# Self-attention of a decoder and of a later block rebuilt around dense projections

### What is the reference?

```python
for l in range(N_LAYERS):
    h = rmsnorm(x, n1[l])
    qkv = h @ Wqkv[l].T + bqkv[l]
    q, k, v = jnp.split(qkv, 3, axis=-1)
    q = apply_rope(split_heads(q, H), cos, sin)   # x*cos + concat(-x2, x1)*sin
    k = apply_rope(split_heads(k, H), cos, sin)
    o = merge_heads(sdpa(q, k, split_heads(v, H), causal_bias)) @ Wo[l].T + bo[l]
    x = x + o
    ...   # cross-attention to 64 context rows, then a gated feed-forward net
# sdpa: softmax(q @ k.T * hd**-0.5 + bias) @ v
...
# later block: x + attention(layernorm(x)) with the same sizes, no mask, no turn
```

### What does the change do?

Both self-attention stages get a function of their own, and the old one is left to the other stages. The projections are dense: 128 features, which are eight heads in place of four slots, come out of one pair of matmuls. The rotary turn is made by GpSimd from a copy whose halves are exchanged by DMA, and GpSimd also makes the three bf16 parts. The high parts go by DMA into a tile of their own for the maxima, which are matmul-ed two heads at a time. The causal mask of the maxima is added by VectorE in the same instruction that reduces them, and the mask of the weights is a GpSimd select that writes zeros above the diagonal after the exponential. Denominators go by DMA to 32 partitions, are inverted there, and come back spread over 128 partitions through DRAM, and GpSimd applies them. The gate and up weights of the decoder's feed-forward net no longer have room beside the rows, and are loaded during the third norm.

```diff
--- before.py
+++ after.py
+def wide_plan(G, steps, diag):
+    n = len(steps)
+    lead = [("p", 0, x, h) for x in "kq" for h in range(NH)]
+    lead += [("swap", 0, x) for x in "kq"] + [("v", 0, i) for i in range(TB // 2)]
+    chain = lambda m: [("c", m, x, h, k) for ks in (range(4), range(4, 7)) for x in "kq" for h in range(NH) for k in ks]
+    lead += chain(0)[0:16] + [("hi", 0)] + chain(0)[16:] + [("stack", 0), ("hi", 1)]
+    lead += [("m", 0, x, a) for x in range(len(diag)) if diag[x][0] < 4 for a in range(2)] + [("split", 0, 0), ("t", 0, 0), ("shift", 0, 0)]
...
+        if g == 0:
+            spread([("m", 0, x, a) for x in range(len(diag)) if diag[x][0] >= 4 for a in range(2)]
+                   + [("split", 0, 1), ("t", 0, 1), ("shift", 0, 1)], 0, 2 * sum(h == 0 for h, _, _ in steps))
+        if g + 1 < G:
+            slots[0 if g else 1].append(("stack", g + 1))
+        if g % 2 == 0 and m + 1 < G // 2:
+            spread([("p", m + 1, x, h) for x in "kq" for h in range(NH)] + [("swap", m + 1, x) for x in "kq"], 0, 6)
+            spread(chain(m + 1), 4, 2 * n - 4)
+        if g % 2 == 1 and g + 1 < G:
+            slots[0].append(("hi", g + 1))
+            slots[2].append(("hi", g + 2))
+        if g % 4 == 2 and g + 2 < G:
+            spread([("v", g // 4 + 1, i) for i in range(TB // 2)], 8, 8)
+        if g % 4 == 0 and g:
+            spread([("y", g // 4 - 1, i) for i in range(TB // 2)], 18, 6)
+        if g + 1 < G:
+            first = 0 if g else 2 * sum(h == 0 for h, _, _ in steps)
+            spread([("m", g + 1, x, a) for x in range(len(diag)) for a in range(2)], first, int(0.94 * (2 * n - first)))
+            slots[2 * n - 1] += [("split", g + 1, 0), ("t", g + 1, 0), ("shift", g + 1, 0)]
...
+            plan += late
+            if late and late[-1][0] == "o":
+                _, gg, hh = late[-1]
+                plan.append(("den", gg, hh))
+                waiting += [(5, ("r", gg, hh)), (5, ("store", gg, hh)), (8, ("bcast", gg, hh)), (11, ("z", gg, hh))]
+            late = [("PV", g, s)]
+            if s == n - 1 or steps[s + 1][0] != h:
+                late.append(("o", g, h))
...
+def wide_attention(nc, tag, T, K, rope, tokens, w, causal, scale, out_rows, loads=()):
+    G = B * HEADS // 4
...
+                if what == "p":
+                    m, x, h = job[1:]
+                    take(pe, job)
+                    for c in range(C):
+                        ins = pe.matmul(bank(job)[:, :], w[x][:, c, (m % 2) * P:(m % 2 + 1) * P],
+                                        tokens(m // 2)[:, c, halves(h)], start=c == 0, stop=c == C - 1)
+                    give(ins, job)
+                elif what == "v":
...
+                elif what == "m":
+                    i, p, cols, _ = pieces[job[2]]
+                    if job[2] == 0 and job[3] == 0:
+                        pe.wait_ge(hi_in[g % 2], 16 * 8 * (g // 2 + 1))
+                    for u in range(2):
+                        take(pe, job + (u,))
+                    for u in range(2):
+                        rows = slice(32 * (2 * job[3] + u), 32 * (2 * job[3] + u) + HD)
+                        ins = pe.matmul(bank(job + (u,))[:, 0:cols], T.hi[rows, g % 2, 0, i * P:(i + 1) * P],
+                                        T.hi[rows, g % 2, 1, p * HALF:p * HALF + cols], start=True, stop=True)
+                        give(ins, job + (u,))
+                elif what == "t":
+                    i0, i1 = span(*job[1:])
+                    take(pe, job)
+                    pe.wait_ge(s["shift_made"], splits[job[1:]])
+                    give(pe.matmul(bank(job)[0:12 * (i1 - i0), 0:P], T.shift12[:, 0:12 * (i1 - i0)], K.ident_bf,
+                                   start=True, stop=True), job)
+                elif what == "S":
+                    st, a = job[2:]
+                    h, i, c0 = steps[st]
+                    if st == 0 and a == 0:
+                        pe.wait_ge(stacked[g % 2], 16 * 12 * (g // 2 + 1))
+                        pe.wait_ge(s["cleared"], 3)
+                    if a == 0 and i == 0 and h < shift_parts(g):
+                        sem, count = shift_in(g, h)
+                        pe.wait_ge(sem, count)
+                    unit = 2 * (g * n_steps + st) + a
+                    if unit >= 2:
+                        pe.wait_ge(s["exp_done"], unit - 1)
+                    for u in range(2):
+                        j = 2 * a + u
+                        ins = pe.matmul(T.scores[:, unit % 2, u, c0:HALF], T.stack_k[0:ROWS, g % 2, j, i * P:(i + 1) * P],
+                                        T.stack_q[0:ROWS, g % 2, j, h * HALF + c0:(h + 1) * HALF], start=True, stop=True)
+                    ins.then_inc(s["scores_full"], 1)
+                elif what == "PV":
+                    st = job[2]
+                    h, i, c0 = steps[st]
+                    n = g * n_steps + st
+                    pe.wait_ge(s["exp_done"], 2 * n + 2)
+                    if (g, st, 1) in masks:
+                        pe.wait_ge(s["masked"], masks[(g, st, 1)])
...
+        @block.scalar
+        def _(act):
+            for job in plan:
+                what, g = job[0], job[1]
+                if what == "p":
+                    m, x, h = job[1:]
+                    arrived(act, job)
+                    if m:
+                        act.wait_ge(s["chain"], links[("c", m - 1, x, h, 6)] + 1)
+                    release(act.activation(T.raw[:, X[x], halves(h)], bank(job)[:, :], ACT.Identity,
+                                           bias=w[x + "_bias"][:, m % 2:m % 2 + 1]), job)
...
+                elif what == "m":
+                    i, p, cols, diag = pieces[job[2]]
+                    if g and job[2] == 0 and job[3] == 0:
+                        dve.wait_ge(s["shift_made"], splits[(g - 1, shift_parts(g - 1) - 1)])
+                    for u in range(2):
+                        j = 2 * job[3] + u
+                        to = T.maxima_wide[:, p, j, i:i + 1]
+                        arrived(dve, job + (u,))
+                        if diag:
+                            ins = dve.tensor_tensor_reduce(bank(job + (u,))[:, 0:cols], bank(job + (u,))[:, 0:cols],
+                                                           K.mask_wide[:, HALF - cols:HALF], -1.0, 3e38, ALU.add, ALU.min, to)
+                        else:
+                            ins = dve.tensor_reduce(to, bank(job + (u,))[:, 0:cols], AX.X, ALU.max, negate=True)
+                        release(ins, job + (u,))
+                elif what == "split":
...
+                    two = max(i0, 4) if causal else i0
+                    if two < i1:
+                        both = T.maxima_wide[:, 0, :, two:i1]
+                        t.add(dve.tensor_tensor(both, both, T.maxima_wide[:, 1, :, two:i1], ALU.min)); t.wait()
+                    t.add(dve.tensor_copy(at(0), rest)); t.wait()
+                    t.add(dve.tensor_tensor(rest, rest, at(0), ALU.subtract)); t.wait()
+                    t.add(dve.tensor_copy(at(1), rest)); t.wait()
+                    t.add(dve.tensor_tensor(rest, rest, at(1), ALU.subtract)); t.wait()
+                    dve.tensor_copy(at(2), rest).then_inc(s["shift_made"], 1)
+                elif what == "r":
+                    h = job[2]
+                    dve.wait_ge(den_in[h], 16 * (g + 1))
+                    if g:
+                        dve.wait_ge(stored[h], 16 * g)
+                    dve.reciprocal(T.inverse[:, h, :], T.den[:, h, :]).then_inc(s["inverse"], 1)
...
+                if what == "c":
+                    m, x, h, k = job[1:]
+                    raw, sw = T.raw[:, X[x], halves(h)], T.sw[:, X[x], halves(h)]
+                    hi, mid, low = (T.parts[:, X[x], part, halves(h)] for part in range(3))
+                    if k == first_op:
+                        consumed(pool, ("p", m, x, h))
+                    else:
+                        pool.wait_ge(s["chain"], links[job[0:4] + (k - 1,)] + 1)
+                    if k == 0:
+                        pool.wait_ge(swapped[x], 16 * 4 * (m + 1))
+                    if k == 3 and m:
+                        for par in range(2):
+                            pool.wait_ge(stacked[par], 16 * 12 * m)
+                            pool.wait_ge(hi_in[par], 16 * 8 * m)
+                    if k == 0:
+                        ins = pool.tensor_tensor(raw, raw, K.cos[:, halves(h)], ALU.mult)
+                    elif k == 1:
+                        ins = pool.tensor_tensor(sw, sw, K.sin[:, halves(h)], ALU.mult)
+                    elif k == 2:
+                        ins = pool.tensor_tensor(raw, raw, sw, ALU.add)
+                    elif k == 3:
+                        ins = pool.tensor_copy(hi, raw)
+                    elif k == 4:
+                        ins = pool.tensor_tensor(raw, raw, hi, ALU.subtract)
+                    elif k == 5:
+                        ins = pool.tensor_copy(mid, raw)
+                    else:
```

(140 more changed lines are left out.)

404 lines of the change are left out of this document (240 added, 164 removed).

### What does the profiler show before the change?

One profiled execution on the slowest core, in us unless ns is written; L12 is line 12 of the kernel. 1 busy time (PEld: TensorE's weight loads), 2 busy tenths in 40 slices (PEclk: granted clock), 3 DMA queues, 4 the chain that ended last, 5 costly groups with the idle time before them and its releaser, 6 DMA issues. The chain is left out here.

```text
span 6172.5 us, 62250 instructions
## 1 busy us (share of the span) xinstructions
PE 5174.9 (84%) x22788; PEld 2617.3 (42%) x22790; DVE 2541.5 (41%) x5632; ACT 1788.1 (29%) x2773; POOL 434.9 (7%) x450
## 2 busy tenths in 40 slices
PE   1589989989988889998988998889488799978688
PEld 0334345543444553444554343455254323235344
DVE  1555522245542225553223554221446576622223
ACT  0133432124333212333311334321011154533110
POOL 0110000011100001010001100000000100000000
PEclk9689889989988898998988898889789799989656
DMA  1111100011100001110001111000100110000000
GB/s 35 66 23 29 24 7 1 18 39 25 24 19 7 18 1 49 25 24 16 1 18 32 26 27 22 7 1 18 43 0 0 28 29 22 22 15 1 34 0 14
DMA packets 79962, 125.07 MB, mean 20 GB/s; under 512 B 35701, under 2 KB 41605, under 8 KB 75237
## 3 DMA queue, kind: packets, MB, share of 16 engines
q1 hardware_dynamic: 75332, 113.31, 7.0%
q10 hardware_dynamic: 4322, 7.74, 0.4%
HBM read 50.73 MB, written 4.19 MB: 9 GB/s over the span
## 5 line engine op out<-in xcount | busy, mean ns | idle before, releaser
L464 ACT ACTIVATE dec_probs<-scores 128x1024 f32<-128x1024 f32 (+3 forms) x832 | 671.4, 825 | 1432.7 <-PE scores L354 594.7
L548 DVE TENSOR_REDUCE dec_maxima<-ring 128x1 f32<-128x512 f32 (+3 forms) x1536 | 787.0, 553 | 246.5 <-PE ring L312 151.9
L351 PE MATMUL scores<-dec_stack_q,dec_stack_k 99*128 99x512 bf16 (+3 forms) x1536 | 445.5, 360 | 61.1 <-DMA dec_stack_q<-dec_shift_rows 36.5
L309 PE MATMUL ring<-dec_parts 32*128 32x512 bf16 (+3 forms) x1536 | 473.9, 367 | 14.7 <-ACT dec_parts L426 10.2
L775 PE MATMUL scores<-normed_T,main_rows 128*128 128x512 f32 x1024 | 442.4, 592 | 5.8 <-PEq L81 5.8
L270 PE MATMUL ring<-normed_T,dec_w_slots 128*128 128x512 f32 x768 | 376.2, 622 | 9.6 <-PEq L81 6.1
L381 PE MATMUL heads_ps<-dec_probs,dec_values 128*17 128x512 f32 (+3 forms) x3072 | 378.2, 568 | 0.1
L548 DVE TENSOR_REDUCE s_maxima<-ring 128x1 f32<-128x512 f32 x512 | 319.6, 684 | 29.7 <-PE ring L309 28.9
L309 PEld LDWEIGHTS ring<-dec_parts 32*128 32x128 bf16 x1536 | 124.5, 92 | 433.8 <-issue 288.0
L464 ACT ACTIVATE s_probs<-scores 128x1024 f32<-128x1024 f32 x256 | 253.6, 1022 | 181.2 <-PE scores L351 178.5
L775 PEld LDWEIGHTS scores<-normed_T,main_rows 128*128 128x128 f32 x1024 | 194.2, 190 | 244.5 <-issue 243.9
(11 more groups left out here) (397 smaller groups left out, 7259.4 us busy)
## 6 DMA issues: line engine op xcount, KB each, us to landing
dec_stack_q<-dec_parts SPq DMA_DIRECT2D x768, 32.0 KB, 2.0
dec_stack_k<-dec_parts SPq DMA_DIRECT2D x768, 32.0 KB, 2.0
dec_w_slots<-in_w_slots SPq DMA_DIRECT2D x9, 1024.0 KB, 5.0
s_stack_q<-s_parts SPq DMA_DIRECT2D x192, 32.0 KB, 1.9
s_stack_k<-s_parts SPq DMA_DIRECT2D x192, 32.0 KB, 2.0
dec_w_outs<-in_w_outs SPq DMA_DIRECT2D x5, 1024.0 KB
main_rows<-in_w_gate SPq DMA_DIRECT2D x4, 1024.0 KB, 6.9
main_rows<-in_w_up SPq DMA_DIRECT2D x4, 1024.0 KB, 9.0
```

Of the source, the lines that this page charges most:

```text
L309: m = pe.matmul(bank(job)[:, 0:cols], narrow(g, "q")[rows, i * P:(i + 1) * P], narrow(g, "k")[rows, p * HALF:p * HALF + cols], start=True, ...
L351: m = pe.matmul(T.scores[:, unit % 2, b, c0:HALF], keys[:, i * P:(i + 1) * P], queries[:, h * HALF + c0:(h + 1) * HALF], start=True, stop= ...
L464: act.activation(T.probs[:, n % 2, a * banks:(a + 1) * banks, c0:HALF], T.scores[:, unit % 2, 0:banks, c0:HALF], ACT.Exp, scale=scale).the ...
L548: release(dve.tensor_reduce(T.maxima[:, p, i, job[2]:job[2] + 1], bank(job)[:, 0:cols], AX.X, ALU.max, negate=True), job)
```

### How fast was the old version?

| | us |
|---|---|
| median of 3 runs (lowest to highest) | 6167.17 (6160.77 to 6174.42) |
| span of the profiled execution, and the time of the slowest of the three | 6172.5, 6174.42 |
| TensorE busy (matmuls) | 5174.9 (84%) |
| TensorE weight loads, overlapping | 2617.3 (42%) |
| VectorE busy | 2541.5 (41%) |
| ScalarE busy | 1788.1 (29%) |
| GpSimd busy | 434.9 (7%) |

### What happened to the run time?

Change in run time: +4.2%.

The kernel became slower: 6431.58 us as the median of five runs (6420.33 to 6458.31), against 6174.42 us for the kernel before (6160.77 to 6193.22). The ratio is 1.0418, with an interval of 1.0389 to 1.0448. The profile shows an execution of 6458.31 us.

What follows compares the result with a forecast made beforehand. TensorE was taken to bound the kernel. About 150 us in each of four layers (600 us) and 80 us in the later block, less 5 to 10 us a layer for reloads, made about 650 us: 5500 us, range 5280 to 5800 us.

Steps and rivals of the forecast that it cites:

- about 200 us of matmuls come off TensorE in a layer: Decoder self-attention: matmuls removed were to take about 200 us off TensorE per layer, leaving some 320 us.
- five lines: Per decoder layer: maxima masks 60.7 us, score masks 53.9, rotary folds 32.0, half of 57.4 for projections, reciprocal spreading 24.3.
- 40 to 60 us a layer are given back in waits: Decoder self-attention: TensorE's waits were to give back 40 to 60 us, so a layer gains about 150 us.
- the first chain of a stage: Self-attention stage start: GpSimd's first chain of steps and its transfers run before the first score, so TensorE waits.
- the select: GpSimd's masking of weights in the decoder: products with the values wait for selects, 128 adding 64 to 128 us.
- the last transfer: Self-attention stages: each group's maxima reach the scores through a last transfer, one of the waits given back.
- the later block gains 80 us: Later self block, without masks and turn: half the projections and the spread were worth about 80 us.
- GpSimd stands near 200 to 250 us a layer: Decoder layer: GpSimd's chains (about 112 us) and selects (64 to 128 us) bring it there; TensorE still sets the pace.
- The price of a select: GpSimd in a decoder layer: each of 128 selects was estimated at 0.5 to 1 us, with no row showing one.
- the strongest way to a slower kernel: A select of some 3.5 us would make GpSimd the limit at about 580 us a layer, the whole about 6230 us.
- The low end of 5280 us: Whole kernel: the fastest time in the predicted range of 5280 to 5800 us.

### Why was the prediction wrong?

**The main cause.** The change was forecast to save 650 us and made the kernel slower by 257 us (6174.42 to 6431.58 us), for two reasons, each worth more than half of that. First, the high parts that the maxima need wait in one DMA queue behind twelve transfers of 128 KB, and TensorE stands still for about 16 us at every second group. With these transfers queued earlier and nothing else changed, the kernel took 6115.75 us: 316 us less, and faster than before the change. Second, TensorE's granted clock fell, to 0.66 in the second layer's stage and 0.63 in the later block, from 0.89 and 0.91. With the maxima's matmuls read from 32 partitions again, 16 of them zeros, the changed kernel took 6279.21 us: 152 us less. Both edits together gave 6041.44 us, 390 us less, so the two overlap. What is left to the forecast of 5500 us is told below, as far as it is known.

**That about 200 us of matmuls come off TensorE in a layer, and shorten it by as much,** is the step that failed. The sum added up the busy times of five lines and took them off the stage, as if each matmul held TensorE for all of its busy time and the others kept their speed. Neither is so.

The busy times of lines overlap. In the kernel before, these are three matmuls in a row, the middle one a mask of the scores, each with the time at which it started and how long it took:

```profile
1431.08 0.22 PE L351 MATMUL scores<-dec_stack_q,dec_stack_k 99*128 99x128 bf16 x1
1431.14 0.22 PE L354 MATMUL scores<-mask_bf,ident_bf 128*128 128x128 bf16 x1
1431.20 0.22 PE L351 MATMUL scores<-dec_stack_q,dec_stack_k 99*128 99x128 bf16 x1
```

The next matmul starts 0.06 us after the mask, not 0.22 us. Over the second layer's stage, the times from the start of a mask matmul of the scores to the next start, or to its end where that came first, add up to 25.1 us, against the 53.9 us of the sum. Counted in this way from the same trace, the masks of the maxima held TensorE for 37.3 us (60.7 in the sum), the folds for 29.0, half of the projections for 28.8 and the spreading of the reciprocals for 21.7: 142 us in place of 200.

The clock gives part of it back. The trace has the clock at every moment, so busy time can be weighted with it, as an estimate of the work at full speed: it fell from 444 to 268 us in that stage. At the old clock, 0.885 while TensorE was busy, the 268 us would have taken 303 us, 198 us less than before. That this is close to the 200 of the forecast is luck. The five terms were too large, and the sum left out other savings: the matmuls that pick the denominators, 15.7 us counted from start to start, are gone too, and those of the maxima, now two heads at a time, held TensorE for 73.6 us in place of 96.5, at the lower clock. At the clock that was granted, 0.70 while it was busy, TensorE needed 385 us: 82 of the 198 us were lost.

The masks of the scores show it best by themselves. Left out of the old kernel, they should have saved 216 us in four layers by the sum, and about 100 us by the times from start to start, if the four are alike. The kernel took 6192.24 us against 6183.72 us, and saved nothing: the clock of the second layer's stage fell from 0.89 to 0.83, though not in every layer. Put back into the kernel with both edits, the same matmuls made it faster, 5977.47 us in place of 6041.44 us. These matmuls, which use all 128 rows, paid for themselves by the clock of their neighbours.

**That 40 to 60 us a layer are given back in waits** was too small. TensorE's idle time in that stage grew from 48 to 190 us, by 142 us. Of the 190 us, 67.3 were waits for the high parts, 43.4 for the maxima's last transfer, 28.0 for their split on VectorE and 42.4 (24.3 and 18.1) for PSUM banks that VectorE had not emptied. The prediction named the first chain of a stage, the select and the last transfer, but not the order of the DMA queue, which can be read in the plan: at every second group the job for the stacks stands ahead of the one for the high parts. So the stage's 198 us less became 25 us more: 82 us went to the clock and 142 us to waits.

**That the later block gains 80 us** was wrong in sign: it lost 156 us (615 to 771 us), the largest single share of the loss. Its work went down by more than was forecast: weighted with the clock in the same way, its 570 busy us before would have become 435 at the old clock. At the lower clock they were 623, which gave 187 us back, and idle time, at which the forecast put nothing, grew from 45 to 148 us. With 32 partitions for the maxima alone the block took 652 us at a clock of 0.83, with the high parts' transfers earlier alone 686 us at 0.70, and with both 604 us at 0.86. That is 11 us less than before the change, for TensorE still stands idle for 127 us, most of it at banks of PSUM (70.2 us in the kernel with both edits, 1.1 us in the kernel before):

```profile
L698 PE MATMUL ring<-s_hi 32*128 32x512 bf16 x512 | 113.7, 435 | 72.7 <-DVE s_maxima L825 70.2 <-DMA s_hi<-s_parts 2.5
```

**That GpSimd stands near 200 to 250 us a layer** was nearly right: 192.75 us in the second layer's stage, just under it. The price of a select, 0.5 to 1 us, had no row behind it. It measured 0.41 us, and the select, which was named as the strongest way to a slower kernel, cost TensorE 3.0 us of waiting in the stage.

The low end of 5280 us stays far from the best of these kernels. What else is missing was not tried: in the second layer's stage with both edits TensorE still waits 43.1 us for the maxima's last transfer, 44.0 us for banks, 29.0 us for the split and 19.7 us for the first high parts, and the clock is 0.71. Which property of a matmul the clock follows, beyond the two that were varied (32 rows against 16, and mask matmuls present or not), is open as well.

The Trainium skill's page "TensorE: Matmul & The Clock Gate", in Part 1: The HAM clock gate, says that the clock is set by how busy TensorE has been recently. If busy is what the profile calls busy, the trace differs: 69.13 busy us of 70 in the later block were run at the lower clock, 1.2 GHz. The same page's section "HAM oscillation — how this bites in real kernels" describes a clock that falls at each wait for a DMA. The trace shows the lower clock in the gap of 15.89 us, but already in the 50 us ahead of it, and taking most of the gaps away left the second layer's clock at 0.66.

### What carries over to other kernels?

Two things stand between the busy time of a line and what its removal saves. Small matmuls overlap their neighbours, so count them from start to start. And the saving holds only if the clock of what is left stays: weight busy time with the granted clock before and after, and be wary when the wide matmuls go and narrow ones remain. Where small transfers that an engine needs next share a queue with large ones that are needed later, the small ones go first; the plan's order shows it before any run does. An engine's own jobs in one order turn one late transfer into idle time for everything behind it.

### What did the runs show of the hardware?

- Rows that hold only zeros counted for the clock: the same maxima on 16 partitions in place of 32 took the old kernel from 6175.77 to 6318.63 us, with the clock of the second layer's stage at 0.81 in place of 0.89.
- TensorE stayed at 1.2 GHz for 70 us while it was busy for 69.13 of them.
- Matmuls with an identity on all 128 rows, added to a kernel, made it faster: 5977.47 us in place of 6041.44 us, with the clock of the second layer's stage at 0.78 in place of 0.71.
- A masked maximum on VectorE is two instructions and dearer than the plain one of the same 512 columns: 715 ns, and 141 ns for reading the accumulator, against 685 ns. The lines of the changed kernel, shapes apart:

```profile
L823 DVE TENSOR_REDUCE dec_maxima<-ring 128x1 f32<-128x512 f32 x512 | 328.4, 685 | 236.0 <-PE ring L697 233.3
L820 DVE CUSTOM_DVE_ANT_0 ring<-ring,dec_mask_wide 128x512 f32<-128x512 f32 x256 | 171.8, 715 | 53.9 <-PE ring L697 51.9
L820 DVE DVE_READ_ACCUMULATOR2_ANT dec_maxima<- 128x1 f32 x1024 | 144.4, 141 | 0.0
```
